# Attention on one core: the products with v and the sums of a key block behind all of the block's score products

**Profile.** The page is one execution under the profiler, slowest core; times in us unless marked ns, Lnnn a source line. Parts: engine busy times, 40 slices in busy tenths (PEclk is TensorE's granted clock), DMA queues, the critical chain, the costliest instruction groups (busy, mean ns, idle before and its releaser), DMA issues. The chain is left out here.

```text
span 2168.1 us, 30320 instructions
## 1 busy us (share of the span) xinstructions
PE 1858.1 (86%) x9562; PEld 1194.0 (55%) x9562; DVE 1225.0 (57%) x2616; ACT 913.2 (42%) x1774; POOL 798.0 (37%) x716
## 2 busy tenths in 40 slices
PE   7999997988889899999999517878897979797987
PEld 6787875433344344444444115656675757575765
DVE  6556675655565577776677105555455545555563
ACT  3132331344444455555555304444444444444454
POOL 3000001222221223332333204656565656565665
PEclk9899997798998899999999759999898989998998
DMA  7465558244443254434332110010101010101000
GB/s 266 149 236 186 207 185 224 61 99 99 98 88 83 73 115 100 98 89 105 79 81 49 64 72 15 6 59 6 61 6 59 6 58 8 59 6 59 5 20 20
DMA packets 130685, 182.07 MB, mean 84 GB/s; under 512 B 12098, under 2 KB 62274, under 8 KB 130126
## 3 DMA queue, kind: packets, MB, share of 16 engines
q1 hardware_dynamic: 130510, 179.96, 29.4%
HBM read 109.13 MB, written 70.27 MB: 83 GB/s over the span
## 5 line engine op out<-in xcount | busy, mean ns | idle before, releaser
L1111 ACT ACTIVATE probsT<-ps_st 128x512 f32<-128x512 f32 (+3 forms) x768 | 351.1, 489 | 392.8 <-PE ps_st L991 387.4
L1517 PE MATMUL bank<-h_part,guT 128*128 128x512 f32 x1408 | 400.6, 407 | 26.6 <-ACT acc L1601 11.2
L1725 DVE SCALAR_TENSOR_TENSOR acc<-bank,gsc,acc 128x512 f32<-128x512 f32 x352 | 263.8, 749 | 264.2 <-ACT acc L1601 181.7
L1001 PE MATMUL ps_s<-kstack,qstack 96*128 96x512 f32 (+1 forms) x768 | 317.6, 447 | 27.2 <-DMA kstack<-k_hi 13.4
L1526 PE MATMUL ps_y<-dnT,act_part 128*128 128x512 f32 x1056 | 312.9, 410 | 21.5 <-POOL act_part L1440 10.8
L1517 PEld LDWEIGHTS bank<-h_part,guT 128*128 128x128 f32 x1408 | 267.9, 193 | 109.3 <-ACT acc L1601 18.5
L1134 DVE CUSTOM_DVE_ANT_0 ps_s<-ps_s,lower 128x384 f32<-128x384 f32 (+3 forms) x512 | 245.2, 510 | 140.1 <-PE ps_s L1001 135.0
L1447 POOL TENSOR_TENSOR acc<-acc,second 128x512 f32<-128x512 f32 x176 | 231.6, 1322 | 207.6 <-DVE acc L1725 205.9
L991 PE MATMUL ps_st<-qstack,kstack 98*128 98x512 f32 (+2 forms) x768 | 272.2, 374 | 40.0 <-DMA qstack<-cT 40.0
L1001 PEld LDWEIGHTS ps_s<-kstack,qstack 96*128 96x128 f32 x768 | 147.3, 203 | 285.7 <-DVE mx L1134 111.8
L1137 DVE TENSOR_REDUCE mx<-ps_s 128x1 f32<-128x512 f32 x256 | 170.6, 686 | 133.6 <-PE ps_s L1001 133.4
(11 more groups left out here) (133 smaller groups left out, 2025.3 us busy)
## 6 DMA issues: line engine op xcount, KB each, us to landing
qstack<-q_hi SPq DMA_DIRECT2D x64, 256.0 KB, 4.5
kstack<-k_hi SPq DMA_DIRECT2D x64, 256.0 KB, 5.8
xh<-in_L_attn_x_dram SPq DMA_DIRECT2D x32, 256.0 KB, 4.1
q_hi<-qk_out SPq DMA_DIRECT2D x32, 256.0 KB, 2.1
q_lo<-qk_out SPq DMA_DIRECT2D x32, 256.0 KB, 2.4
k_hi<-qk_out SPq DMA_DIRECT2D x32, 256.0 KB, 2.0
k_lo<-qk_out SPq DMA_DIRECT2D x32, 256.0 KB, 2.3
v_rows<-v_out SPq DMA_DIRECT2D x32, 256.0 KB, 2.0
```

Source lines behind the costliest of these rows:

```text
L1001: ins = pe.matmul(ps_s[u % 2][:, a * width:(a + 1) * width], qstack[m % 2][0:STACK_K, h, i * P:(i + 1) * P], kstack[m % 2][0:STACK_K, h, f ...
L1111: act.activation(probsT[blk % RING][:, h, at:HALF], ps_st[u % RING][:, at:HALF], ACT.Exp).then_inc(exp_done, 1)
L1517: ins = pe.matmul(span.bank(unit)[:], guT[:, g, o:o + P], h_part[y][:, g, :], start=(y == 0), stop=(y == 1))
L1725: dve.scalar_tensor_tensor(out=a, in0=span.bank(unit)[:], scalar=gsc[:, o:o + 1], in1=a, op0=ALU.mult, op1=ALU.add).then_inc(dve_freed, 1)
```

**Timings so far.**

| what | value |
|---|---|
| time, median of 3 runs | 2168.63 us (2164.55 to 2172.39) |
| profiled execution: its time, its span | 2169.81 us, 2168.1 us |
| TensorE (PE) busy over the span | 1858.1 us, 86% |
| VectorE (DVE) / ScalarE (ACT) busy over the span | 1225.0 us, 57% / 913.2 us, 42% |
| 770 to 1190 us, inside attention: PE / DVE / ACT busy | 406.64 / 300.13 / 231.29 us of 420 |
| granted TensorE clock in that stretch | 1.00 |
| denominators read out (L1162) in that stretch | 17, two to a step: 49.4 us a step |
| PE waits in that stretch, `ps_o` L1024 for L1111 | 7.0 us in 9 waits, longest 0.8 |
| PE waits in that stretch, `ps_s` L1001 for L1134 and L1137 | 4.3 us in 16 waits, longest 0.3 |

**Computes.**

```
h = layernorm(x) * (1 + ca) + sa                       # x: (4, 1024, 512), modulation from silu(c) @ wmod
q, k, v = h @ Wq, h @ Wk, h @ Wv                       # 16 heads of 32
scores = einsum('bthd,bshd->bhts', q, k) * tril        # masked scores are 0, not -inf
attn = softmax(scores / sqrt(T))
x = x + ga * (einsum('bhts,bshd->bthd', attn, v) @ Wo)
h = layernorm(x) * (1 + cb) + sb
x = x + gb * rmsnorm(down(silu(gate(h)) * up(h)))      # weights in fp4 with group scales
```

**Modification.** In TensorE's loop over the blocks, the four transposed score products and the row-score units now alternate without anything between them; whatever units are left follow; then come the products with v and the sums of the block two back, one after the other, and the miscellaneous products last. No other engine's program changes, and no product is added or left out.

```diff
                         if n >= 0:
-                            transposed_scores(n, blk, 0)
+                            for h in range(GH):
+                                transposed_scores(n, blk, h)
+                                if h < GH - 1:
+                                    next_unit()
+                        while units:
                             next_unit()
-                            transposed_scores(n, blk, 1)
+                        if n >= 0:
                             products(NBLK * n + blk - LAG, sums=False)
-                            next_unit()
-                            transposed_scores(n, blk, 2)
                             products(NBLK * n + blk - LAG, sums=True)
-                            next_unit()
-                            transposed_scores(n, blk, 3)
                         if blk in MISC and (n >= 0 if blk < 2 else n < STEPS - 1):
                             misc(n, MISC[blk])
-                        while units:
-                            next_unit()
```

**Outcome.** New time over old: 1.0314, so slower.

The changed kernel takes 2237.91 us (median of 4 runs, 2230.5 to 2241.89) against 2168.5 us for the one before: the ratio is 1.0314, with a 95% interval of 1.0286 to 1.0343. The profiled execution spans 2240.2 us.

A forecast was written before the change was run, and what follows sets the result against it. TensorE, 97% busy, was taken to set attention's pace; 7 + 1 + 5 - 3.6 - 0.8 = 8.6 us per step gave 129 us over 15 steps, taken as 100 for partly hidden stalls: 2270 us, range 2215 to 2315.

The forecast's parts named there:

- The read-out's stop: Attention, twice per step: VectorE held 3.05 us by read-out and inversion, about 2.5 us beyond the usual stall, 5 us per step.
- The wait for the third score unit: Every block: two PSUM buffers make the third unit start at about 1.55 us, TensorE idle 0.6 us, 7 us per step.
- the fourth unit: Four blocks of a step have a fourth score unit, claimed to add about 1 us per step.
- The short wait before the first product of a half: TensorE's wait there, 0.8 us per step in all, was claimed to go.
- The gain on the other side: Grouping a block's two product groups saves one entry, one exit and seam overlap: 0.3 us per block, 3.6 us per step.
- The sum of a late step: Net loss of an attention step with next-step scores: 7 + 1 + 5 - 3.6 - 0.8 = 8.6 us.
- Fifteen equal steps: The 8.6 us loss applied to all 15 steps that have next-step scores: 129 us, taken as 100 us for partly hidden stalls.
- The last step: The attention step without next-step scores, claimed to gain some 4 us.
- The other side: VectorE, 29% idle, keeps pace in the burst; only 0.3 us per block over 192 blocks is felt: about 2111 us; faster 0.06.

**Why the prediction was right, and where its steps missed.**

The prediction said slower, 2270 us in a range of 2215 to 2315 us; the time was 2237.91 us. The direction was right, and the stop at the read-outs, which turned out to be the main cause, was one of its terms; but the prediction made it the second largest, behind a wait in every block. That wait was too large, the low clock behind a stop was missing, and so were the slow first steps. That the time came out within the range is in part luck, since these misses cancel.

**The main cause.** The change puts the sums that end a half of the queries behind all score products of their block. VectorE then reads them out and inverts for 3.07 us (971.92 to 974.99) just as TensorE enters a run of score products that has two buffers, so TensorE stops for 2.1 to 2.3 us twice a step and afterwards runs at the low clock. With the whole change kept and only the inversion moved behind the next block's maxima, a late step falls from 56.6 to 49.2 us, against 47.9 before the change: 7.4 of the 8.7 us go with it. With the old order put back in the four blocks around the read-outs alone, it falls to 50.2 us, 6.4 of the 8.7 us. In both the granted clock of 770 to 1190 us is 1.00 again, from 0.91. The later inversion was not run in the kernel before, so whether it gains something of its own is not shown.

**The read-out's stop, forecast at 5 us a step.** The idle part, beyond the usual wait for the two buffers, was sized high: moving the inversion took 1.77 us of idle time out of one of the two stops and 1.76 us out of the other, and left the waits of 0.50 and 0.31 us that such blocks have anyway. That is 3.5 us a step.

**The clock: a missing step.** The prediction counted idle time and took TensorE's pace as given. After the stop of 2.25 us the granted clock read 0.50 for 4.9 us and 0.74 for 2.1 more, and products that take 2.41 us at the full clock took 4.51 us. Both stops together lose about 4 us a step this way (7.4 less 3.5; the products right behind the two stops alone took 2.10 and 1.53 us longer), as much as the idle time itself or a little more. The Trainium skill, in "TensorE: Matmul & The Clock Gate", section "HAM oscillation — how this bites in real kernels", describes this pattern for a kernel that waits 3 to 5 us for a DMA between groups of matmuls: the clock drops in the wait, and the next group starts slow. This trace agrees on the pattern, with 0.50 already behind a wait of 2.25 us, here one for VectorE.

**The wait for the third score unit, forecast at 0.6 us in every block, 8 us a step with the fourth unit: too large.** A full-width block shows 0.47 us from the third transposed product to the third score unit (984.95 to 985.42), against 0.24 us dense: 0.23 us of wait. In the 65 blocks without a read-out's stop between 780 and 1140 us it is 0.35 us in the mean, 0.15 to 0.56. The prediction's time for the third unit's start was good: 1.55 us behind the block's first product, against 1.51 us here (983.91 to 985.42). What the prediction left out is the third transposed product, which stands between the second unit and the third: densely issued, the third unit would be due at 1.20 us and not at 0.96 us, so 0.35 us of wait was to be expected where it counted 0.6. A wait that was not forecast stands beside it: the transposed products wait for ScalarE to free one of their three buffers, 5.5 us in 16 waits of 770 to 1190 us, 0.7 us a step. The short wait before the first product of a half went, as forecast. The gain on the other side was sized well: the two groups together take 1.85 us (959.68 to 961.53) where each took 1.00 us, and one entry and one exit fall away, 0.34 us a block against a forecast of 0.3. Net of gains, what is left of the loss is 1.3 us a step with the inversion moved, or 2.3 us with four blocks threaded, where the prediction had 3.6 apart from the read-out.

**The sum of a late step came out nearly right, 8.7 us against 8.6, but by luck**: the missing 4 us of slow products made up for 1.5 us too much at the read-outs and 2.3 us too much in the other blocks.

**Fifteen equal steps: the step that failed.** The prediction read the cost of a step in a late stretch and multiplied it by 15, for 129 us, then took 100 because part of the stalls might hide behind the miscellaneous products. Nothing of the kind shows: the late steps lost the full 8.7 us. What really took the rest is the first five steps. Before, TensorE waited there 40.0 us in five waits for the maxima's 8 KB transfer, behind the large weight pieces, and fell to the low clock after each; a step took 60.6 us. In the changed kernel the wait is 2.2 us in all and a step takes 57.2 us, as a late one does: the slower order costs there what it costs everywhere, and the waits that go give back more, so on balance these steps gained 3.4 us each. With two weight pieces in each step instead of three, the kernel before falls to 2103.73 us and the changed one stays at 2240.04 us, and the change costs 136.3 us, close to the 129 us of the forecast sum. The 40 us stood among TensorE's waits of the kernel before, as a wait at one line; what the prediction left out is that they all lie in the first five steps.

**The last step, forecast to gain some 4 us, lost 2.5 us.** It has no score units. From its first transposed product to the last reading of the denominators it took 36.5 us before (1184.56 to 1221.06) and 39.0 us after (1251.21 to 1290.20): its transposed products now wait for ScalarE in most blocks, 0.2 to 0.5 us each, and the clock falls to 0.55 for 3.4 us (1258.3 to 1261.7).

**The other side.** That VectorE's 29% of idle time would carry the burst did not happen: an average share says nothing of a stretch in which 3 us of its work come in one piece.

**What to carry to other kernels.**

Before grouping one engine's work, look for the longest single hold of the engine that frees its buffers, and ask what the first engine still has to do during it; threaded work that seems to cost a little at each boundary may be what covers that hold. Count a stop of TensorE with the slow products after it, not as idle time alone. And before a cost per step is multiplied, read the length of all steps: steps that wait for something else hide what is added to them.

**What the runs showed of the hardware that was not expected.**

A stop of 2.25 us cost TensorE another 2.1 us, since the clock was granted at 0.50 in the 4.9 us behind it; kernels whose waits stayed at or under 0.8 us (the four blocks threaded) or 0.5 us (the inversion moved) kept 1.00 through 770 to 1190 us. The length of one wait does not settle it, though: in the last step of the changed kernel the clock fell to 0.55 at 1258.3 us, where no wait of TensorE in the 7 us before was longer than 0.52 us.

An 8 KB transfer took some 17 us to arrive (issued at 697.76, its reader went on at 715.38) behind three 352 KB pieces that each go to eight partitions, issued from 677.64 on, and six loads of queries and keys of 256 KB, issued from 692.67 on. While such pieces ran alone, the trace shows the DMA engines at a mean share of 0.10, at 45 GB/s, in this window before:

```profile
688.00:690.00 2.00, 2.00 (x17) 0.86 (x17) 1.14 (x2) 0.83 (x3) 0.02 (x1) 1.00 0.10 45
```

That is 1.6 of 16 engines, so I infer that the small transfer stood in line at engines that the pieces held; with two pieces a step, and the same loads of queries and keys, it was always in time, which fits, but on which engines it ran is not shown. The Trainium skill, in "DMA: Bandwidth & Descriptors", section "Why a DMA increments its semaphore by 16 and not by 1", says that the slowest dimension of a transfer's pattern limits how many engines it gets, and that these are then the lowest-numbered ones; the share of 0.10 agrees with few engines. Why a late step only 2.3 us longer, with four blocks threaded, already loses most of those waits stays open.
